# One decoder layer on one core: Pool's stores move between its roots, and SP takes the last wait

## The chip, the core and the metric

The kernel runs on one core of a Trainium2 chip as one program. A core has five engines, each with its own instruction queue: TensorE (PE in the profile), VectorE (DVE), ScalarE (ACT), GpSimd (POOL, also "Pool" below) and SyncE (SP), which here only issues DMAs. Engines wait for each other and for DMAs on semaphores. The metric is the device time of one execution in microseconds.

## What is computed

One decoder layer over 8 sequences of 256 tokens and width 128, with a context of 512 tokens each: self-attention, cross-attention with 16 heads, and a feed-forward part of 8 experts, each followed by a residual sum and a layer norm. Only the last part matters here:

```
routing_indices = jnp.argmax(einsum('sbh,eh->sbe', x, router_w), axis=-1)
for e in range(8):
    mask = (routing_indices == e)[..., None]
    xe = where(mask, x, 0)
    g, u = einsum('sbh,ih->sbi', xe, gate_w[e]), einsum('sbh,ih->sbi', xe, up_w[e])
    out = out + where(mask, einsum('sbi,hi->sbh', silu(g) * u, down_w[e]), 0)
x = layernorm(x + out)          # (x - mean) / sqrt(var + 1e-5)
```

## The kernel before

The program first runs both attentions, batch by batch, and scatters each token's row (its 128 values and its number) with an indirect DMA from Pool (line 882) into a table `slots` in HBM, sorted by expert. The order of all work is written out by hand, engine by engine; nothing is scheduled by a tool.

The function `experts` then works through the table in 23 tiles of 128 tokens (`NS` = 16 + 8 - 1), numbered 0 to 22, each tile with one expert's weights. For a tile, SP loads 128 rows (`xs`), and then

- PE turns the tile (`psXs`), ACT copies it out (`xsT`), PE makes the gate and up products (`psG`, `psU`, line 1316);
- ACT takes the silu (line 1390), DVE multiplies it with the up part (`hid`, line 1286), PE turns that (`psH`), ACT copies it out (`hidT`), PE brings it down (`psYs`);
- DVE adds the residual (`t`, line 1297), takes mean and variance (`st`, `mv`, lines 1299 and 1301) and adds epsilon (`ve`, line 1303);
- Pool raises `ve` to the power -0.5 (`rstd`, line 1419), called the root below;
- DVE applies mean and root (`y`, line 1290);
- Pool scatters the 128 rows of `y` to their places in the output with an indirect DMA (line 1423), called the store. Pool itself computes the DMA's descriptors; the profile's span of a store is that work, and the rows land later. Each store adds 16 to the semaphore `stored` when it has landed.

DVE's queue runs in turns: in turn s it does `hidden(s)`, then `normed(s - 3)` (the y of tile s-3), then `summed(s - 2)` (t, statistics and ve of tile s-2). So in one turn the y of a tile comes just ahead of the sum of the next. After turn 22 there is no `hidden` any more, and the last turns hold only y's and sums. `rstd3` and `t3` have three buffers, `y3` one for each tile.

Pool's queue in this stage holds 23 roots and 23 stores and nothing else. In the kernel before, root s stands ahead of store s-1, and behind the last store Pool waits until all 23 have landed (line 1426). SP's queue holds the loads of tiles 5 to 22 (line 1408), ends with them, and has no wait behind. At the end of the program (its closing line, 1435) every engine runs a DRAIN of its own pipeline, the others report to Pool, and Pool releases them.

Of the kernel before, what the change touches and what calls it, by code (L numbers as in the profile page):

```python
# [10 lines left out]
U32 = mybir.dt.uint32  # L11
ALU = mybir.AluOpType
# [184 lines left out]
def load_tile(sp, w, s, tile, landed):  # L197
    rows = w["slots"].rearrange("(s p) c -> p s c", p=P)
    sp.dma_start(w["experts_buffers"]["xs"][:, s, :], rows[:, bass.ds(tile, 1)].rearrange("p s c -> p (s c)")).then_inc(landed, 16)
# [1044 lines left out]
def experts(nc, ctx, w, io):  # L1244


    out = io["out"].rearrange("b s d -> (b s) d")
    NTOK, D = out.shape
    NT, NE, F = NTOK // P, w["gu"].shape[1], w["gu"].shape[2] // 2
    NS = NT + NE - 1  # L1250
# [3 lines left out]
    def sem(name):  # L1254
        return w["whole"].enter_context(nc.semaphore("x_" + name))

    def number_of(name, s):
        table, n = ("early", s) if s < EARLY else ("late", s - EARLY)
        return w["list"][table][name][0:1, n:n + 1]

    xs, xsT, silu, hid, hidT, t3, st3, mv3, ve3, rstd3, y3, half3, warm = (
        w["experts_buffers"][n] for n in ("xs", "xsT", "silu", "hid", "hidT", "t3", "st3", "mv3", "ve3", "rstd3", "y3", "half3", "warm"))
# [6 lines left out]
    RING = len(w["tile_in"])  # L1269
    tile_in = w["tile_in"]  # L1270
    stored = sem("rows_stored")
    xT_done, xT_taken, gu_done, silu_ready = (sem(n) for n in ("xs_turned", "xsT_ready", "gu_done", "silu_ready"))
    hid_ready, hT_done, hT_taken, y_done, t3_ready = (sem(n) for n in ("hid_ready", "hid_turned", "hidT_ready", "y_done", "t3_ready"))
    st3_ready, mv3_ready, ve3_ready, rstd3_ready, y3_ready = (
        sem(n) for n in ("st3_ready", "mv3_ready", "ve3_ready", "rstd3_ready", "y3_ready"))
# [3 lines left out]
    @block.vector  # L1279
    def _(dve):  # L1280
        V = nc.vector
        def hidden(s):
            dve.wait_ge(silu_ready, s + 1)
            if s >= 2:
                dve.wait_ge(hT_done, s - 1)
            V.tensor_tensor(hid[:, s % 2, 0:F], silu[:, s % 2, :], psU[:, s % 2, 0:F], ALU.mult).then_inc(hid_ready, 1)  # L1286

        def normed(s):
            dve.wait_ge(rstd3_ready, s + 1)
            V.tensor_scalar(y3[:, s], t3[:, s % 3], mv3[:, s % 3, 0:1], rstd3[:, s % 3:s % 3 + 1],  # L1290
                            ALU.subtract, ALU.mult).then_inc(y3_ready, 1)

        def summed(s):
            q = s % 3
            dve.wait_ge(y_done, s + 1)
            dve.wait_ge(tile_in[s % RING], 16 * (s // RING + 1))
            V.tensor_tensor(t3[:, q], psY[:, s % 2, 0:D], xs[:, s, 0:D], ALU.add).then_inc(t3_ready, 1)
            dve.wait_ge(t3_ready, s + 1)
            V.bn_stats(st3[:, s % 2], t3[:, q]).then_inc(st3_ready, 1)
            dve.wait_ge(st3_ready, s + 1)  # L1300
            V.bn_aggr(mv3[:, q], st3[:, s % 2]).then_inc(mv3_ready, 1)
            dve.wait_ge(mv3_ready, s + 1)
            V.tensor_scalar(ve3[:, q:q + 1], mv3[:, q, 1:2], LN_EPS, None, ALU.add).then_inc(ve3_ready, 1)  # L1303

        for s in range(NS + 4):
            if s < NS:
                hidden(s)
            if 0 <= s - 3 < NS:
                normed(s - 3)
            if 0 <= s - 2 < NS:  # L1310
                summed(s - 2)
# [87 lines left out]
    @block.sync  # L1399
    def _(sp):  # L1400
        sp.wait_ge(w["background_in"], 16 * len(w["background"]))
        sp.wait_ge(w["list_ready"], 2)
        sp.wait_ge(w["scattered"], 32 * NT // 2)
        for s in range(EARLY, NS):
            tile = sp.value_load(number_of("tile_at", s), min_val=0, max_val=w["list_end"])
            if s >= RING:
                sp.wait_ge(tile_in[s % RING], 16 * (s // RING))
            load_tile(sp, w, s, tile, tile_in[s % RING])

    @block.gpsimd  # L1410
    def _(pool):
        Q = nc.gpsimd
        Q.memset(half3[:], -0.5).then_inc(half_set, 1)
        pool.wait_ge(half_set, 1)
        for s in range(NS + 1):
            if s < NS:
                q = s % 3
                pool.wait_ge(ve3_ready, s + 1)
                Q.tensor_tensor(rstd3[:, q:q + 1], ve3[:, q:q + 1], half3[:], ALU.pow).then_inc(rstd3_ready, 1)  # L1419
            if s >= 1:  # L1420
                pool.wait_ge(y3_ready, s)
                pool.wait_ge(tile_in[(s - 1) % RING], 16 * ((s - 1) // RING + 1))
                Q.indirect_dma_start(out=out, out_offset=bass.IndirectOffsetOnAxis(ap=xs[:, s - 1, D:D + 1].bitcast(U32), axis=0),  # L1423
                                     in_=y3[:, s - 1, :], in_offset=None, bounds_check=NTOK - 1,
                                     oob_is_err=False).then_inc(stored, 16)
        pool.wait_ge(stored, 16 * NS)


def decoder_layer(nc, x, xT, ctxT, first_weights, weights, bias_rows, gate_up, down, out):
# [5 lines left out]
    with ExitStack() as whole:  # L1435
# [63 lines left out]
        with ExitStack() as ctx:  # L1499
            experts(nc, ctx, w, io)  # L1500
# [55 lines left out]
```

## Time and profile before

| | us |
|---|---|
| median of 3 runs | 301.12 |
| lowest and highest | 301.09, 303.07 |
| the profiled execution: its own time | 301.18 |
| the profiled execution: span from first to last instruction | 299.4 |
| experts' stage, first to last root | 241.4 to 291.4 |

The span is what the trace shows; the time of the same execution is 1.78 us longer. Sums are made against the profiled execution's own time.

The views read are: the busy share of each engine over the span; a table of busy time by stretches of the span; the timeline of single instructions, with their start, length and, in brackets, the idle time of the engine ahead of them and what ended it; and the list of instructions by source line, which alone shows queue instructions (POOLq, SPq) such as a test of a semaphore or a DRAIN. Times of the timeline are microseconds from the span's start.

### The profile page before, as it was taken

The page shows a single profiled execution, that of the slowest core. Times are in us where ns is not written, and L with a number is a line of the kernel's source. Part 1 is how long each engine was busy: PE and PEld are TensorE (multiplying, and loading weights), DVE is VectorE, ACT ScalarE, POOL GpSimd, SP SyncE. Part 2 cuts the span into 40 slices and gives each one's busy share as a digit, 9 for nine tenths or more (in the row PEclk, how much of TensorE's full clock was granted, in tenths as well). Part 3 has the DMA queues.
Part 4 walks back from the last instruction along what each step waited for, and adds up shares of the span by engine and source line. Part 5 has one row for each costly group of instructions (what it writes and reads, how often), then busy time and mean ns, then how long its engine had stood idle before and what let it go on. Part 6 is the DMA issues. An engine that isn't in the chain of part 4 may idle for free.

```text
span 299.4 us, 10411 instructions
## 1 busy us (share of the span) xinstructions
PE 252.9 (84%) x4102; PEld 167.9 (56%) x4102; DVE 173.9 (58%) x546; ACT 169.8 (57%) x250; POOL 120.6 (40%) x163
## 2 busy tenths in 40 slices
PE   0946699999999999999999989979433999999950
PEld 0735265466566576576587545434321587778740
DVE  0453444467867866866857865246645167766760
ACT  1220277887886886786786787977010254444520
POOL 9423350250281381381381281200202037676772
PEclk9995599999999999999999999999555599999995
DMA  7095349658769668668848668210550223000000
GB/s 218 24 128 97 118 83 141 205 166 143 221 171 163 213 172 146 221 169 144 240 146 146 173 170 143 93 36 5 135 147 24 54 65 83 23 22 23 22 18 6
DMA packets 33989, 35.31 MB, mean 118 GB/s; under 512 B 3970, under 2 KB 29317, under 8 KB 33937
## 3 DMA queue, kind: packets, MB, share of 16 engines
q1 hardware_dynamic: 30696, 30.56, 44.3%
q0 software_dynamic: 1248, 2.14, 2.7%
q10 hardware_dynamic: 1992, 1.90, 2.1%
q8 instruction: 35, 0.57, 0.9%
q14 instruction: 18, 0.14, 0.2%
HBM read 17.13 MB, written 9.52 MB: 89 GB/s over the span
## 4 chain that ended last, share of the span: by engine, by line
PE 56%; issue 14%; POOL 9%; DMA 8%; DVE 7%; ACT 3%; ACTq 1%; SPq 1%; POOLq 0%; DVEq 0%
PE psO L431 16%; PE psS L431 15%; PE psX L431 11%; PE psY L431 9%; POOL out L1423 8%; DMA xTb<-xT 2%; DMA oT<-outputs_and_sums 2%; DMA outputs_and_sums<-oS 2%; ACT p L598 2%; PE psG L1316 1%; DMA slots<-x2s,slot 1%; DVE rden L757 1%; DMA qst<-q_parts 1%; PE psU L1316 1%; DMA q_parts<-qsplit 1%
## 5 line engine op out<-in xcount | busy, mean ns | idle before, releaser
L598 ACT ACTIVATE p<-psS 128x1024 f32<-128x1024 f32 x128 | 127.1, 1024 | 45.7 <-PE psS L431 44.6
L431 PE MATMUL psO<-p,vaug 128*32 128x256 f32 x1024 | 81.8, 383 | 3.0 <-ACT p L598 1.8
L431 PE MATMUL psS<-qst,kst 128*32 128x512 bf16 x1024 | 81.6, 383 | 0.2 <-DMA qst<-q_parts 0.2
L431 PEld LDWEIGHTS psS<-qst,kst 128*32 128x32 bf16 x1024 | 32.2, 97 | 22.4 <-issue 1.0
L431 PEld LDWEIGHTS psO<-p,vaug 128*32 128x32 f32 x1024 | 30.3, 109 | 25.6 <-ACT p L598 13.1
L882 POOL DMA_INDIRECT slots<-x2s,slot x16 | 16.3, 1018 | 25.7 <-DVE slot L122 22.4
L1423 POOL DMA_INDIRECT out<-y,xs x23 | 23.9, 1039 | 5.4 <-issue 5.4
L1286 DVE TENSOR_TENSOR hid<-silu,psU 128x352 f32<-128x352 f32 x23 | 12.0, 521 | 21.0 <-ACT silu L1390 21.0
L1390 ACT ACTIVATE silu<-psG 128x352 f32<-128x352 f32 x23 | 10.7, 464 | 21.1 <-PE psU L1316 21.1
L1419 POOL TENSOR_TENSOR rstd<-ve,half 128x1 f32<-128x1 f32 x23 | 13.0, 567 | 23.3 <-DVE ve L1303 23.0
L1316 PE MATMUL psYs<-down_sb,hidT 128*128 x138 | 19.3, 276 | 1.3 <-ACT hidT L1397 1.3
L1316 PE MATMUL psG<-gu,xsT 128*128 x46 | 19.6, 510 | 1.0 <-ACT xsT L1381 1.0
L1316 PEld LDWEIGHTS psYs<-down_sb,hidT 128*128 128x128 f32 x138 | 17.3, 191 | 5.1 <-issue 4.9
L850 POOL TENSOR_TENSOR rstd<-ve,half 128x2 f32<-128x2 f32 x8 | 5.7, 707 | 34.7 <-DVE ve L653 34.7
L1316 PE MATMUL psU<-gu,xsT 128*128 x46 | 18.6, 488 | 0.0
L1397 ACT ACTIVATE hidT<-psH 128x384 f32<-128x384 f32 x23 | 11.3, 491 | 11.7 <-PE psH L1340 11.7
L872 POOL TENSOR_TENSOR rstd<-ve,half 128x2 f32<-128x2 f32 x8 | 5.7, 716 | 27.6 <-DVE ve L653 27.6
L757 DVE RECIPROCAL rden<-oT 128x256 f32<-128x256 f32 x7 | 12.2, 1747 | 7.0 <-DMA oT<-outputs_and_sums 7.0
L690 DVE TENSOR_REDUCE negmax<-psY 128x2 f32<-128x512 f32 x8 | 5.5, 691 | 17.0 <-PE psY L431 17.0
L431 PE MATMUL psY<-xTb,first_weights_sb 128*32 128x256 f32 (+1 forms) x100 | 8.3, 391 | 6.9 <-DMA xTb<-xT 6.9
L587 ACT ACTIVATE p<-psY,shift 128x256 f32<-128x256 f32 x16 | 7.4, 470 | 11.7 <-DVE shift L693 10.3
L828 POOL CAST qsplit<-qrest 128x256 bf16<-128x256 f32 x8 | 3.2, 397 | 25.2 <-DVE qrest L640 25.2
(183 smaller groups left out, 430.6 us busy)
## 6 DMA issues: line engine op xcount, KB each, us to landing
kst<-ksplit SPq DMA_DIRECT2D x64, 128.0 KB, 4.5
outputs_and_sums<-oS SPq DMA_DIRECT2D x7, 512.0 KB, 2.6
qst<-q_parts SPq DMA_DIRECT2D x30, 96.0 KB
gu<-gate_up SPq DMA_DIRECT2D x8, 352.0 KB, 4.6
ctxb<-ctxT SPq DMA_DIRECT2D x8, 256.0 KB, 3.8
oT<-outputs_and_sums SPq DMA_DIRECT2D x14, 128.0 KB
q_parts<-qsplit SPq DMA_DIRECT2D x8, 192.0 KB
xs<-slots SPq DMA_DIRECT2D x23, 66.0 KB, 1.8
```

What stands on the lines that cost most here:

```text
L431: return nc.tensor.matmul(out_, l, r, start=start, stop=stop, **k)
L587: last = nc.scalar.activation(p1[:, n, :], ps[bank_of["s1", i]][:, n * S:(n + 1) * S], ACT.Exp, scale=SCALE, bias=shift1[:, n:n + 1], accu ...
L598: nc.scalar.activation(p2[:, c % NP2, :], psS[:, c % 2, :], ACT.Exp, scale=SCALE, bias=-CEILING).then_inc(probs_ready, 1)
L757: V.reciprocal(rden[:], oT[:, 1]).then_inc(rden_ready, 1)
L850: Q.tensor_tensor(rstd1[:], ve1[:], half[:], ALU.pow).then_inc(rstd1_ready, 1)
L882: Q.indirect_dma_start(out=w["slots"], out_offset=bass.IndirectOffsetOnAxis(ap=r["slot"][:, n:n + 1], axis=0), in_=x2s[:, n, :], in_offset ...
L1286: V.tensor_tensor(hid[:, s % 2, 0:F], silu[:, s % 2, :], psU[:, s % 2, 0:F], ALU.mult).then_inc(hid_ready, 1)
L1316: return nc.tensor.matmul(out_, l, r, start=start, stop=stop)
L1390: nc.scalar.activation(silu[:, s % 2, :], psG[:, s % 2, 0:F], ACT.Silu).then_inc(silu_ready, 1)
L1397: nc.scalar.activation(hidT[:, (s - 1) % 2].rearrange("p n t -> p (n t)"), psH[:, 0:FC * P], ACT.Identity).then_inc(hT_taken, 1)
L1419: Q.tensor_tensor(rstd3[:, q:q + 1], ve3[:, q:q + 1], half3[:], ALU.pow).then_inc(rstd3_ready, 1)
L1423: Q.indirect_dma_start(out=out, out_offset=bass.IndirectOffsetOnAxis(ap=xs[:, s - 1, D:D + 1].bitcast(U32), axis=0), in_=y3[:, s - 1, :], ...
```

## The change

Pool's two kinds of work become two small functions, and their order changes: root 0, store 0, root 1, store 1, and so on, so that store s stands between root s and root s+1. Before, store s stood behind root s+1. The wait for all 23 stores leaves Pool's queue and stands at the end of SP's. The instructions themselves are the same.

```diff
@@ def experts, SP's queue @@
             load_tile(sp, w, s, tile, tile_in[s % RING])
+        sp.wait_ge(stored, 16 * NS)

@@ def experts, Pool's queue @@
         pool.wait_ge(half_set, 1)
-        for s in range(NS + 1):
-            if s < NS:
-                q = s % 3
-                pool.wait_ge(ve3_ready, s + 1)
-                Q.tensor_tensor(rstd3[:, q:q + 1], ve3[:, q:q + 1], half3[:], ALU.pow).then_inc(rstd3_ready, 1)
-            if s >= 1:
-                pool.wait_ge(y3_ready, s)
-                pool.wait_ge(tile_in[(s - 1) % RING], 16 * ((s - 1) // RING + 1))
-                Q.indirect_dma_start(out=out, out_offset=..., in_=y3[:, s - 1, :], ...).then_inc(stored, 16)
-        pool.wait_ge(stored, 16 * NS)
+
+        def root(s):
+            q = s % 3
+            pool.wait_ge(ve3_ready, s + 1)
+            Q.tensor_tensor(rstd3[:, q:q + 1], ve3[:, q:q + 1], half3[:], ALU.pow).then_inc(rstd3_ready, 1)
+
+        def store(s):
+            pool.wait_ge(y3_ready, s + 1)
+            pool.wait_ge(tile_in[s % RING], 16 * (s // RING + 1))
+            Q.indirect_dma_start(out=out, out_offset=..., in_=y3[:, s, :], ...).then_inc(stored, 16)
+
+        root(0)
+        for s in range(NS):
+            store(s)
+            if s + 1 < NS:
+                root(s + 1)
```

Pool's queue at the start of the stage, before. The names in brackets are the semaphores that an instruction waits for: `x_ve3_ready` counts variances, `x_y3_ready` counts y's.

```order
L1419 TENSOR_TENSOR rstd<-ve,half 128x1 [waits x_ve3_ready,x_half_set]
L1419 TENSOR_TENSOR rstd<-ve,half 128x1 [waits x_ve3_ready]
L1423 DMA out<-y,xs 2048x128 [waits x_tile_in0,x_y3_ready]
L1419 TENSOR_TENSOR rstd<-ve,half 128x1 [waits x_ve3_ready]
L1423 DMA out<-y,xs 2048x128 [waits x_tile_in1,x_y3_ready]
```

The same place in the change:

```order
L1420 TENSOR_TENSOR rstd<-ve,half 128x1 [waits x_ve3_ready,x_half_set]
L1425 DMA out<-y,xs 2048x128 [waits x_tile_in0,x_y3_ready]
L1420 TENSOR_TENSOR rstd<-ve,half 128x1 [waits x_ve3_ready]
L1425 DMA out<-y,xs 2048x128 [waits x_tile_in1,x_y3_ready]
L1420 TENSOR_TENSOR rstd<-ve,half 128x1 [waits x_ve3_ready]
```

The store of tile 0 stood behind the root of tile 1 and stands ahead of it now; so for every tile.

Pool's queue at the end of the program, before:

```order
L1419 TENSOR_TENSOR rstd<-ve,half 128x1 [waits x_ve3_ready]
L1423 DMA out<-y,xs 2048x128 [waits x_tile_in4,x_y3_ready]
L1419 TENSOR_TENSOR rstd<-ve,half 128x1 [waits x_ve3_ready]
L1423 DMA out<-y,xs 2048x128 [waits x_tile_in5,x_y3_ready]
L1423 DMA out<-y,xs 2048x128 [waits x_tile_in6,x_y3_ready]
L1435 UNCONDITIONAL_BRANCH [waits x_rows_stored]
```

The same place in the change:

```order
L1420 TENSOR_TENSOR rstd<-ve,half 128x1 [waits x_ve3_ready]
L1425 DMA out<-y,xs 2048x128 [waits x_tile_in5,x_y3_ready]
L1420 TENSOR_TENSOR rstd<-ve,half 128x1 [waits x_ve3_ready]
L1425 DMA out<-y,xs 2048x128 [waits x_tile_in6,x_y3_ready]
L1442 UNCONDITIONAL_BRANCH
```

The last two stores stood next to each other and have the last root between them now, and the closing branch of Pool waits for nothing. SP's queue ends so in the change, where its branch waited for nothing before:

```order
L199 ISA [waits x_tile_in6]
L199 DMA xs<-slots 128x132
L1442 UNCONDITIONAL_BRANCH [waits x_rows_stored]
```

The wait for all stores is SP's now.

## Rows read from the trace of the kernel before

**Rows 1.** The page's first part: busy time, share of the span, instructions of each engine
```profile
PE 252.9 (84%) x4102; PEld 167.9 (56%) x4102; DVE 173.9 (58%) x546; ACT 169.8 (57%) x250; POOL 120.6 (40%) x163
```

**Rows 2.** Stretches: length, busy us of PE, PEld, DVE, ACT, POOL, clock, DMA share, GB/s
```profile
261.00:263.30 2.30, 2.30 (x16) 1.83 (x15) 1.61 (x7) 1.12 (x3) 1.91 (x3) 1.00 0.08 23
...
294.60:299.40 4.80, 0.00 (x0) 0.00 (x0) 0.00 (x0) 0.00 (x0) 0.00 (x0) 0.50 0.01 0
```

**Rows 3.** Timeline (start, length, engine, line, instruction, idle before), tile 0's y
```profile
242.53 0.34 DVE L1290 TENSOR_SCALAR y<-t,mv,rstd 128x128 f32<-128x128 f32 x1
```

**Rows 4.** Timeline, one tile of the steady part: a root and a hidden product
```profile
273.73 0.57 POOL L1419 TENSOR_TENSOR rstd<-ve,half 128x1 f32<-128x1 f32 x1 [0.48 <-DVE ve L1303]
...
274.22 0.52 DVE L1286 TENSOR_TENSOR hid<-silu,psU 128x352 f32<-128x352 f32 x1 [0.58 <-ACT silu L1390]
```

**Rows 5.** Timeline, DVE and POOL after the last hidden product
```profile
286.13 0.34 DVE L1290 TENSOR_SCALAR y<-t,mv,rstd 128x128 f32<-128x128 f32 x1
...
288.10 0.34 DVE L1290 TENSOR_SCALAR y<-t,mv,rstd 128x128 f32<-128x128 f32 x1 [0.69 <-POOL rstd L1419]
...
290.07 0.35 DVE L1290 TENSOR_SCALAR y<-t,mv,rstd 128x128 f32<-128x128 f32 x1 [0.69 <-POOL rstd L1419]
290.25 1.07 POOL L1423 DMA_INDIRECT out<-y,xs  x1 [0.22 <-issue]
...
291.20 0.15 DVE L1303 TENSOR_SCALAR ve<-mv 128x1 f32<-128x1 f32 x1
291.44 0.57 POOL L1419 TENSOR_TENSOR rstd<-ve,half 128x1 f32<-128x1 f32 x1
292.05 0.35 DVE L1290 TENSOR_SCALAR y<-t,mv,rstd 128x128 f32<-128x128 f32 x1 [0.69 <-POOL rstd L1419]
...
293.60 0.98 POOL L1423 DMA_INDIRECT out<-y,xs  x1 [0.30 <-issue]
```

**Rows 6.** Instructions of the closing line: durations ns min/median/max, first and last start
```profile
L1435 POOLq EVENT_SEMAPHORE  x2: 17/17/17, 299.2 to 299.3; - x2
L1435 SPq DRAIN  x1: 130/130/130, 252.2 to 252.2; - x1
...
L1435 POOLq COMPARE_BRANCH  x1: 38/38/38, 295.7 to 295.7; - x1
L1435 POOLq DRAIN  x1: 3257/3257/3257, 295.9 to 295.9; - x1
```

**Rows 7.** Instructions of the program's opening line: Pool's drain
```profile
L1548 POOLq DRAIN  x1: 169/169/169, 0.3 to 0.3; - x1
```

**Rows 8.** Timeline: the scatters to slots that followed their cast at once
```profile
189.25 0.17 DVE L122 CAST slot<-slot_f 128x2 uint32<-128x2 f32 x1
...
189.71 1.06 POOL L882 DMA_INDIRECT slots<-x2s,slot  x1 [7.07 <-DVE slot L122]
...
211.13 0.17 DVE L122 CAST slot<-slot_f 128x2 uint32<-128x2 f32 x1
...
211.59 1.03 POOL L882 DMA_INDIRECT slots<-x2s,slot  x1 [9.05 <-DVE slot L122]
...
225.54 0.17 DVE L122 CAST slot<-slot_f 128x2 uint32<-128x2 f32 x1
...
226.49 1.03 POOL L882 DMA_INDIRECT slots<-x2s,slot  x1 [6.29 <-DVE slot L122]
```

**Rows 9.** Instructions of the stores' line: the MOVE ahead of each
```profile
L1423 POOLq MOVE  x23: 29/29/35, 243.9 to 292.4; - x23
```

**Rows 10.** The page's costliest groups: the stores (busy us, mean ns, idle before)
```profile
L1423 POOL DMA_INDIRECT out<-y,xs x23 | 23.9, 1039 | 5.4 <-issue 5.4
```

**Rows 11.** Timeline of POOL: an instruction right behind a scatter's descriptors
```profile
109.48 0.96 POOL L882 DMA_INDIRECT slots<-x2s,slot  x1 [0.31 <-issue]
110.46 0.62 POOL L841 TENSOR_TENSOR sq<-qsplit 128x256 bf16<-128x256 bf16 x1
```

**Rows 12.** Timeline of POOL: the one late store of the steady part
```profile
261.06 1.08 POOL L1423 DMA_INDIRECT out<-y,xs  x1 [0.53 <-issue]
```

More of the change, by code:

```diff
@@ L1414, in _ @@
         pool.wait_ge(half_set, 1)
-        for s in range(NS + 1):
-            if s < NS:
-                q = s % 3
-                pool.wait_ge(ve3_ready, s + 1)
-                Q.tensor_tensor(rstd3[:, q:q + 1], ve3[:, q:q + 1], half3[:], ALU.pow).then_inc(rstd3_ready, 1)
-            if s >= 1:
-                pool.wait_ge(y3_ready, s)
-                pool.wait_ge(tile_in[(s - 1) % RING], 16 * ((s - 1) // RING + 1))
-                Q.indirect_dma_start(out=out, out_offset=bass.IndirectOffsetOnAxis(ap=xs[:, s - 1, D:D + 1].bitcast(U32), axis=0),
-                                     in_=y3[:, s - 1, :], in_offset=None, bounds_check=NTOK - 1,
-                                     oob_is_err=False).then_inc(stored, 16)
-        pool.wait_ge(stored, 16 * NS)
+        def root(s):
[5 more added lines that the diff above has]
+            pool.wait_ge(tile_in[s % RING], 16 * (s // RING + 1))
+            Q.indirect_dma_start(out=out, out_offset=bass.IndirectOffsetOnAxis(ap=xs[:, s, D:D + 1].bitcast(U32), axis=0),
+                                 in_=y3[:, s, :], in_offset=None, bounds_check=NTOK - 1,
+                                 oob_is_err=False).then_inc(stored, 16)
+        root(0)
[3 more added lines that the diff above has]
+                root(s + 1)
 def decoder_layer(nc, x, xT, ctxT, first_weights, weights, bias_rows, gate_up, down, out):
```

## The prediction, made before the result was known

> **What bounds the kernel now.** I read the share of busy time first. TensorE leads with 84% of the span [rows 1], but the change touches only the experts' stage, so the table by stretches comes next. In one tile of its steady part PE is busy 2.30 of 2.30 us, and after 294.60 no engine is busy at all [rows 2]. So there are three regimes: a steady part set by PE, a run-out of the last tiles after PE's last gate and up products, and an end in which nothing computes.
>
> The steady period comes from the first y and the last one that still follows a "hidden" instruction: 286.13 - 242.53 = 43.60 us over 19 tiles, 2.295 us each [rows 3, 5]. The chain of waits walks through POOL in this stage, since it steps to the instruction before on the same engine where it finds no other releaser. It isn't the bound there: each root waits 0.48 us for VectorE's variance with Pool idle [rows 4].
>
> In the run-out the y's start 1.97 us apart (286.13, 288.10, 290.07, 292.05), each released by its root [rows 5]. The loop is y, sum, statistics, variance, root.
>
> Last, the queue instructions of the program's closing line. Pool's test of the store count passes at 295.7, then Pool's DRAIN takes 3257 ns from 295.9, and at 299.2 to 299.3 the closing semaphores end the program [rows 6]. SP's own drain took 130 ns and ran at 252.2. Pool's drain therefore stands whole behind the last store.
>
> **The change at the end.** Pool no longer waits for the stores, so its DRAIN can follow the descriptors of store 22. Those end at 293.60 + 0.98 = 294.58 [rows 5], and the drain began at 295.9: 1.3 us of waiting ahead of it. I take the 3.26 us as a length that doesn't depend on what came before, because it was paid although every store had long landed. Gain: 1.3 us. SP takes over the wait. Nothing is queued behind it: its last instruction before the end was the drain at 252.2 [rows 6], so it idles from there on. It is released when the rows land, 295.7 - 293.60 = 2.1 us after the store's start, and needs about 0.13 us of drain, well within Pool's 3.26. Two rows bound the drain: nothing gained if it can't end until 3.26 us after the landing, and nearly all of it gained if it is like Pool's drain at the start of the program, 169 ns [rows 7]. I stay near the first kind of reading, a fixed length, as that row had no DMA before it.
>
> The Trainium skill (VectorE: DVE Perf Modes, section "The DRAIN you can't avoid") speaks of drains at a program's start and end as boilerplate of about 12 ns on all engines. By it the move of the wait would gain some 0 us and the sum below would be +0.7. The trace disagrees for Pool, with 3257 ns.
>
> **The change in the loop.** Before, Pool runs root s, then store s-1. Store 20 starts at 290.25 and its y ended at 288.10 + 0.34 = 288.44, 1.8 us earlier [rows 5]: the data are never what a store waits for. Now store s stands between root s and root s+1. It needs y s, and y s needs root s. That makes a ring, root s, y s, store s, root s+1, with no other tile's work in it. Its length:
> - root end to y start: 0.04 (291.44 + 0.57 to 292.05) [rows 5]
> - y: 0.34 [rows 5]
> - y end to store start. No store waited for its y before, except behind another store. The nearest are the scatters to `slots`, which start on a VectorE cast: 189.25 + 0.17 to 189.71 and 211.13 + 0.17 to 211.59 are 0.29 us each, and a third, 225.54 + 0.17 to 226.49, is 0.78 [rows 8]. In the out-store a MOVE of 29 ns stands between wait and DMA [rows 9], so 0.32. I take the two that agree; 0.28 and 0.78 are the ends.
> - descriptors: 1.03, that of the scatters which started on an idle Pool [rows 8]; the out-stores' mean is 1.04 [rows 10], and 1.07 in the run-out [rows 5]
> - descriptors' end to the next instruction that needs nothing: 0.02 (109.48 + 0.96 to 110.46) [rows 11]. The 0.12 from 290.25 + 1.07 to 291.44 [rows 5] is an upper end, but there the root waited for the variance too, which ended at 291.35.
> - root: 0.57 [rows 5]
>
> Sum 0.04 + 0.34 + 0.32 + 1.03 + 0.02 + 0.57 = 2.32 us. The variance that root s+1 also needs is ready 1.28 us after y's start (290.07 to 291.20 + 0.15) [rows 5], before the store ends at 1.69, so it doesn't count.
>
> So in the steady part 2.32 replaces 2.295: 19 x 0.025 = +0.48 us, hidden from PE (hid waits 0.58 us for silu with VectorE idle [rows 4], and the y's fall behind by less than that). In the run-out 2.32 replaces 1.97: 3 x 0.35 = +1.04. Then y 22 starts at 242.53 + 22 x 2.32 = 293.57 instead of 292.05, +1.52. Store 22 no longer stands behind store 21: it starts 0.35 + 0.32 after y's start, at 294.24, where it started 1.55 after. Against 293.60 that is +0.64. Its descriptors take 1.03 instead of 0.98 as second of a pair, so they end at 295.27, +0.69.
>
> Moved work that costs nothing: 23 roots and 23 stores are issued as before, on the same queue; the waits for `tile_in` had long been met; SP's tile loads stand ahead of its new wait.
>
> **Sum:** +0.69 - 1.3 = -0.6 us. The profiled execution took 301.18, so 300.6 by it; the median is 301.12, 0.06 lower. I predict **300.5 us**. The two terms nearly cancel: a ring of 2.35 us (22 x C = 294.58 + 1.3 - 1.03 - 0.67 - 242.53 = 51.65) is break-even. Own range: with 0.28 and no gap the ring is 2.26, below the steady period; y 22 starts at 286.13 + 3 x 2.26 = 292.91, the last descriptors end at 294.57, and all 1.3 us are won: 299.8. With 1.07 it is 2.36, +1.6 - 1.3: 301.4.
>
> **Rivals.**
> 1. Slower: the ring is longer than I make it. With 0.12 ahead of the root and 1.07 for the descriptors it is 2.47, y 22 starts at 296.87, and the last descriptors end 4.0 us later than before; less 1.3, 303.8. Halfway, at 2.40, it is 302.3. It decides above 2.35. For it: the steady period and my sum are 0.02 apart, and every hundredth costs 0.22 us. Against it: the 0.12 has another cause. One store in the steady part came 0.53 us after its root instead of 0.22 [rows 12], so single slips are real, and now they would not be absorbed.
> 2. Pool's drain isn't free to start: it ends 3.26 us after the landing whoever waits. Then only the loop's cost is left, 294.24 + 2.1 = 296.3 against 295.7: 301.7.
> 3. The drain is short when it follows work directly (169 ns [rows 7]). Then SP's wait is the end: landing 296.3, 0.2 from its test to its drain, 0.13 for that and 0.2 for the closing semaphores, about 296.9 against 299.4: 298.7.
> 4. A lock between VectorE and Pool: the third scatter waited 0.78 us while VectorE ran four small instructions [rows 8]. The ring would be 0.49 longer, 2.81, and the kernel near 312. Against it: the gaps ahead of all 23 out-stores sum to 5.4 us, 0.23 each [rows 10], beside the same VectorE instructions.
>
> For rival 4 the Trainium skill has a mechanism (SBUF — State Buffer, "Who interferes with whom"): a VectorE instruction with two SBUF inputs contends with a GpSimd one that reads SBUF. Behind y stands the sum t, with one input in PSUM; by that rule it doesn't contend. The trace agrees so far as the out-stores' mean is 1.04 us beside t.
>
> **Chances.** Forecast 0.54, rival 1 0.17, rival 2 0.17, rival 3 0.06, rival 4 0.03, nothing moves at all (the end is set outside both) 0.03. The range 299.2 to 302.6 leaves out rival 3, rival 4 and the upper half of rival 1, 0.18. 1% is 3.0 us, about what a measurement of this kernel tells from no change. Faster than 298.1 needs rival 3 with a ring that costs nothing: 0.02. Slower than 304.1 needs rival 4 or a ring over 2.48: 0.05. The rest, 0.93, is within 1%.
>
> **What would show it.** y starts 2.32 us apart all through, the last near 293.6; each store about 0.32 us behind its y's end; root right behind the store's descriptors, no longer waiting for the variance; Pool's drain starting by 295.3 with 3.26 us; SP's test passing near 296.3, before the drain's end. Wrong would be y's at 2.40 or more apart, or a drain that starts early and ends no earlier than 3.2 us after the landing.

## The result, and the profile after

The changed kernel takes **312.19 us** (median of 4 runs, 310.19 to 313.76) against 301.11 us before; the ratio is 1.0326, 95% interval 1.0281 to 1.0372. It is slower by 11.1 us, and the forecast of 300.5 and its range, 299.2 to 302.6, were wrong. The profiled execution took 311.2 us with a span of 309.4.

The page's shares hardly tell of it: PE does the same work and is at 83% instead of 84%, and POOL is busy for the same 120.6 us.

```profile
span 309.4 us, 10411 instructions
...
PE 258.0 (83%) x4102; PEld 166.6 (54%) x4102; DVE 174.3 (56%) x546; ACT 169.7 (55%) x250; POOL 120.6 (39%) x163
```

The groups tell more (busy us, mean ns, idle time ahead). The stores answer to [rows 10]: as many, as long, but with 27.9 us of idle time ahead of them, all ended by y, where there were 5.4. The y's now wait 24.6 us for roots.

```profile
L1425 POOL DMA_INDIRECT out<-y,xs x23 | 23.8, 1034 | 27.9 <-DVE y L1290 27.9
L1290 DVE TENSOR_SCALAR y<-t,mv,rstd 128x128 f32<-128x128 f32 x23 | 8.0, 346 | 24.6 <-POOL rstd L1420 24.6
```

The timeline of the last tiles answers to [rows 5]. Each y starts 2.82 us after the one before, where it was 1.97 in the run-out. From the end of the last y, 303.71 + 0.35, to the last store, 304.87, pass 0.81 us, though VectorE computes nothing any more.

```profile
300.89 0.35 DVE L1290 TENSOR_SCALAR y<-t,mv,rstd 128x128 f32<-128x128 f32 x1 [1.54 <-POOL rstd L1420]
...
302.04 1.03 POOL L1425 DMA_INDIRECT out<-y,xs  x1 [1.19 <-DVE y L1290]
303.11 0.57 POOL L1420 TENSOR_TENSOR rstd<-ve,half 128x1 f32<-128x1 f32 x1
303.71 0.35 DVE L1290 TENSOR_SCALAR y<-t,mv,rstd 128x128 f32<-128x128 f32 x1 [1.55 <-POOL rstd L1420]
304.87 1.03 POOL L1425 DMA_INDIRECT out<-y,xs  x1 [1.19 <-DVE y L1290]
```

The same period holds in the steady part. The chain of waits (start, length, what; "issue" is time in which nothing visible is waited for) shows one full ring, and where its time lies: y 0.36, then a MOVE of 0.03 on Pool's queue, then 0.74 of issue, then the store's descriptors (0.18 + 0.88) and the root 0.58.

```profile
264.16 0.36 DVE y L1290
264.52 0.02 issue
264.55 0.03 POOLq L1425
264.58 0.74 issue
265.32 0.18 POOL out L1425
265.50 0.88 issue
266.38 0.58 POOL rstd L1420
```

The closing line answers to [rows 6]. Pool's drain now begins at 304.6, beside the descriptors of the last store, and ends with 304.6 + 4.53 = 309.2, which is 3.26 us after those descriptors' end at 305.9. SP's test of the store count passes at 307.0, long before.

```profile
L1442 POOLq DRAIN  x1: 4532/4532/4532, 304.6 to 304.6; - x1
L1442 SPq COMPARE_BRANCH  x1: 32/32/32, 307.0 to 307.0; - x1
```

For what follows one number is steadier than the medians: the time from the start of the first y to the end of the span. The kernel before varied between 299.1 and 306.8 us over the later runs, while in the traces the part from the first y on repeats within 0.02 us (55.54 and 55.55 for one kernel that was traced twice, 55.97 and 55.95 for another); the scatter lies ahead of it (the first y starts between 241.3 and 245.3 in the traces). By this number the change cost 67.87 - 56.84 = 11.03 us. All times of the table are in us.

| profiled execution | first to last y | last store starts (from first y) | descriptors' end to end of span | first y to end |
|---|---|---|---|---|
| before | 49.51 | 51.07 | 4.80 | 56.84 |
| changed | 62.19 | 63.34 | 3.49 | 67.87 |
| only the wait moved | 49.51 | 51.07 | 3.50 | 55.54 |
| only the order changed | 62.20 | 63.35 | 4.79 | 69.18 |
| changed, register | 50.80 | 51.44 | 3.50 | 55.97 |
| changed, register, waits swapped | 62.19 | 63.33 | 3.50 | 67.86 |
| changed, no root | 48.24 | 49.38 | 3.49 | 53.86 |
| only the wait moved, early drain | 49.51 | 51.07 | 2.34 | 54.39 |
| only the wait moved, four drains | 50.04 | 51.60 | 1.64 | 54.22 |

### The profile page after: what moved, and what is told of

The parts are those of the page before. It is cut to its first block, busy times and chain, and to the rows that moved or that the text cites. A ratio compares the mean times of both kernels' runs of the same rounds, so it can differ in the third digit from the quotient of the medians.

```text
span 309.4 us, 10411 instructions
## 1 busy us (share of the span) xinstructions
PE 258.0 (83%) x4102; PEld 166.6 (54%) x4102; DVE 174.3 (56%) x546; ACT 169.7 (55%) x250; POOL 120.6 (39%) x163
## 4 chain that ended last, share of the span: by engine, by line
PE 54%; issue 16%; DVE 9%; DMA 8%; POOL 6%; ACT 2%; ACTq 1%; POOLq 1%; SPq 1%; DVEq 0%
PE psO L431 16%; PE psS L431 15%; PE psX L431 10%; PE psY L431 9%; POOL rstd L1420 4%; DVE y L1290 3%; DMA outputs_and_sums<-oS 2%; DMA xTb<-xT 2%; DMA oT<-outputs_and_sums 2%; ACT p L598 2%; PE psG L1316 2%; POOL out L1425 1%; DMA slots<-x2s,slot 1%; PE psU L1316 1%; DVE rden L757 1%
## 5 line engine op out<-in xcount | busy, mean ns | idle before, releaser
L431 PE MATMUL psO<-p,vaug 128*32 128x256 f32 x1024 | 80.3, 382 | 3.0 <-ACT p L598 1.8
L431 PE MATMUL psS<-qst,kst 128*32 128x512 bf16 x1024 | 80.1, 383 | 0.4 <-DMA qst<-q_parts 0.4
L431 PEld LDWEIGHTS psS<-qst,kst 128*32 128x32 bf16 x1024 | 31.4, 97 | 23.1 <-issue 1.2
L431 PEld LDWEIGHTS psO<-p,vaug 128*32 128x32 f32 x1024 | 29.2, 109 | 25.2 <-ACT p L598 12.4
L1425 POOL DMA_INDIRECT out<-y,xs x23 | 23.8, 1034 | 27.9 <-DVE y L1290 27.9
L1316 PE MATMUL psYs<-down_sb,hidT 128*128 x138 | 21.2, 291 | 2.7 <-DVE t L1297 2.6
L1290 DVE TENSOR_SCALAR y<-t,mv,rstd 128x128 f32<-128x128 f32 x23 | 8.0, 346 | 24.6 <-POOL rstd L1420 24.6
```

The costliest lines, as they stand in the source:

```text
L431: return nc.tensor.matmul(out_, l, r, start=start, stop=stop, **k)
L1316: return nc.tensor.matmul(out_, l, r, start=start, stop=stop)
```

## Experiments

### The two halves of the change

Only the wait for the stores moves:

```diff
             load_tile(sp, w, s, tile, tile_in[s % RING])
+        sp.wait_ge(stored, 16 * NS)
...
-        pool.wait_ge(stored, 16 * NS)
```

> The order of Pool's work as before the change; only the wait for all stores moves from Pool to SP. Theory: Pool's last drain lasts 3.26 us from the end of the last store's descriptors, whoever waits for the landing, and started 1.3 us late before. Expected: 301.1 - 1.3 = 299.8 us, the drain ending 3.26 us after the last descriptors. Rival (the drain ends no earlier than 3.2 us after the landing): 301.1. Rival (the drain is short when it follows work directly): about 298.4.

Measured 301.48 us against 302.52 for the kernel before on the same chip, ratio 0.9964 (0.9926 to 1.0001), which alone doesn't tell the two apart. The same kernel once more:

> Only the wait moved to SP, once more, with more rounds. By the traces it should be 1.3 us below the kernel before (ratio 0.9957).

Measured 300.89, ratio 0.9952 (0.9922 to 0.9982): a small gain, clear of one. First y to end fell by 1.30 us. In the first of the two traces the last descriptors end at 296.33 + 0.98 = 297.31 and the drain, from 295.7 with 4.88, at 300.6: 3.26 us later again.

```profile
L1435 POOLq DRAIN  x1: 4884/4884/4884, 295.7 to 295.7; - x1
L1435 SPq COMPARE_BRANCH  x1: 33/33/33, 298.4 to 298.4; - x1
```

Only the order changes, and Pool keeps the wait:

```diff
-        sp.wait_ge(stored, 16 * NS)
...
             if s + 1 < NS:
                 root(s + 1)
+        pool.wait_ge(stored, 16 * NS)
```

> Only the order of Pool's work changes (store s between root s and root s+1); the wait for all stores stays with Pool. Theory: the order costs the ring root, y, store, root of 2.83 us a tile, and the moved wait gave back 1.3 us, so without it 312.2 + 1.3 = 313.5 us. Rival (the moved wait itself did the damage, the order little): near 301.7 us, y's 2.3 us apart.

Measured 314.35 us, ratio 1.0417 (1.0359 to 1.0475); first y to end 69.18. So the order costs 12.34 us (69.18 - 56.84) and the wait's move gives back 1.30, or 69.18 - 67.87 = 1.31 beside the new order. They simply add.

### What the 0.81 us between y and store are

Three readings were open: a lock between VectorE and Pool; the MOVE; or, third, that Pool's queue must first get a DMA ready, which it can do beside other work only if no wait stops it ahead of the DMA. The store's row bound, `NTOK - 1`, is what the MOVE loads. With it in a register once, no MOVE stands in the loop:

```diff
         pool.wait_ge(half_set, 1)
+        last_token = pool.alloc_register("last_token")
+        pool.reg_mov(last_token, NTOK - 1)
...
-                                 in_=y3[:, s, :], in_offset=None, bounds_check=NTOK - 1,
+                                 in_=y3[:, s, :], in_offset=None, bounds_check=last_token,
```

> The changed kernel, but the bound of the store's row numbers is put into a register once, ahead of the loop, so that no MOVE stands between the wait for y and the store. Theory (Pool's sequencer takes some 0.7 us to get a DMA ready, from the point at which it reaches it; it did that beside the root before, and does it behind the wait now because the wait sits on the MOVE): the wait then sits on the DMA itself, y end to store start falls from 0.82 to 0.29 us, the ring from 2.83 to 2.33 us, and the time to 312.2 - 22 x 0.5 = 301.2 us, near 300.5. Rival (a lock between VectorE's sum and statistics and the descriptors): no change, 312.2 us. Rival (the MOVE's own 29 ns count, nothing else): 311.5 us.

Measured 301.01 us, ratio 0.9972 (0.9936 to 1.0009): 11 us are gone with a register. Repeated:

> The changed order with the register and SP's wait, once more, with more rounds. By the traces (first y to the end 55.97 us against 55.54 with only the wait moved and 56.85 before) it should be 0.9 us below the kernel before and 0.4 us above the one with only the wait moved.

Measured 301.77, ratio 0.9976 (0.994 to 1.0011). Its interval and that of the kernel with only the wait moved overlap; in the traces it ends 0.4 us later (55.97 and 55.95 against 55.54 and 55.55). In its timeline the store starts 0.29 us after its y (263.44 + 0.35 to 264.08), and the y's are 2.31 us apart on average (2.32 here).

```profile
263.44 0.35 DVE L1290 TENSOR_SCALAR y<-t,mv,rstd 128x128 f32<-128x128 f32 x1
...
264.08 1.03 POOL L1427 DMA_INDIRECT out<-y,xs  x1 [0.67 <-DVE y L1290]
...
265.15 0.57 POOL L1422 TENSOR_TENSOR rstd<-ve,half 128x1 f32<-128x1 f32 x1
...
265.76 0.35 DVE L1290 TENSOR_SCALAR y<-t,mv,rstd 128x128 f32<-128x128 f32 x1
```

That leaves the MOVE itself, or the register, as the cause. In the next kernel there is no MOVE either, and the same two waits are written in the other order:

```diff
-            pool.wait_ge(y3_ready, s + 1)
             pool.wait_ge(tile_in[s % RING], 16 * (s // RING + 1))
+            pool.wait_ge(y3_ready, s + 1)
```

> As the run with the register, but the two waits of a store are written in the other order, so that the wait for y becomes an instruction of its own ahead of the DMA and the DMA carries the wait for its input tile, which is long met. No MOVE in the loop. Theory (a sequencer held by a wait can't get the DMA ready): y end to store start is 0.75 to 0.82 us again, the ring 2.8 us, 311 to 312 us. Rival (the register operand or the MOVE was the cost, not the place of the wait): 301.2 us as with the register.

Measured 312.55 us, ratio 1.0337 (1.0287 to 1.0387). Two lines swapped cost 11 us. The first wait written rides on the DMA; the second becomes an instruction of its own ahead of it. The list by line shows that instruction in the kernel with the register (first line), where its last start, 292.5, is ahead of the last y, and here (second line), where it waits for y. Behind them the last y and store of this kernel:

```profile
L1426 POOLq EVENT_SEMAPHORE  x23: 17/17/17, 241.4 to 292.5; - x23
...
L1426 POOLq EVENT_SEMAPHORE  x23: 17/17/17, 244.7 to 306.9; - x23
```

```profile
306.53 0.35 DVE L1290 TENSOR_SCALAR y<-t,mv,rstd 128x128 f32<-128x128 f32 x1 [1.53 <-POOL rstd L1422]
307.66 1.03 POOL L1427 DMA_INDIRECT out<-y,xs  x1 [1.17 <-DVE y L1290]
```

The wait ends at 306.9, as y does (306.88), and the store starts 0.78 us after y: 0.79 in nearly all tiles, 0.01 to 0.02 less than with the MOVE. So it is the place of the wait. The lock falls as well: VectorE's work beside the stores is the same with 0.29 and with 0.79, and behind the last y it computes nothing.

The Trainium skill (Perfetto Trace Analysis, section "DMA Instruction — SWDGE (GPSIMD)") draws the same order: the sequencer first decodes such an instruction and pushes it into a wait queue, and the wait for its semaphores is served there. The trace agrees: 0.29 us with the wait on the DMA, 0.79 to 0.81 with a wait ahead of it.

### Whether a late store costs anything by itself

Here the root is taken out of the ring. The power of -0.5 is left out: VectorE writes variance plus epsilon where the root would stand, and Pool only stores. The MOVE stays.

```diff
-            V.tensor_scalar(ve3[:, q:q + 1], mv3[:, q, 1:2], LN_EPS, None, ALU.add).then_inc(ve3_ready, 1)
+            V.tensor_scalar(rstd3[:, q:q + 1], mv3[:, q, 1:2], LN_EPS, None, ALU.add).then_inc(rstd3_ready, 1)
...
-        root(0)
         for s in range(NS):
             store(s)
-            if s + 1 < NS:
-                root(s + 1)
```

> The changed kernel with no root: Pool only stores, and VectorE writes variance plus epsilon where the root would stand (the power of -0.5 is left out, so the normed rows are not the reference's). The store's late start behind its y stays. Theory (0.81 us between y and store cost time only because root s+1 queues behind store s): y's are 2.295 us apart in the steady part and about 1.35 us in the run-out, the gap is still 0.81 us, and the end comes about 2.3 us earlier than with only the wait moved: near 298 us. Rival (late stores cost by themselves): above 305 us.

Measured 299.57 us, ratio 0.9887 (0.9859 to 0.9915). The gap between y and store is still 0.79 to 0.86 us, and the steady y's are 43.59 / 19 = 2.294 apart, as before.

```profile
285.40 0.34 DVE L1290 TENSOR_SCALAR y<-t,mv,rstd 128x128 f32<-128x128 f32 x1
...
286.53 0.98 POOL L1420 DMA_INDIRECT out<-y,xs  x1 [1.31 <-DVE y L1290]
...
287.69 0.34 DVE L1290 TENSOR_SCALAR y<-t,mv,rstd 128x128 f32<-128x128 f32 x1
```

First y to end is 53.86, 1.7 below the kernel with only the wait moved; I had expected 2.3, and the last tile's sum waits 0.52 us for PE instead. In the loop a late store alone costs nothing. It cost because the next root stood behind it.

### What the last drain consists of

Two drains stand in Pool's idle time ahead of the first root, with the old order and SP's wait:

```diff
         pool.wait_ge(half_set, 1)
+        pool.drain()
+        pool.drain()
```

> The kernel before with the wait moved to SP, and two drains one after the other in Pool's idle time ahead of the first root (from 229 to 241 us of the span). Theory (the last drain's 3.26 us are what any drain of Pool costs once there were indirect DMAs, whether or not they have landed): the first of the two takes about 3.3 us, the second too, and the last one again ends 3.26 us after the last descriptors. Rival (a drain tidies up what the DMAs since the last drain left, in proportion): the first takes longer than the last, the second about 0.17 us, and the last one gets shorter than 3.26 us after the descriptors' end.

One execution, 300.56 us. The first took 3715 ns, the second 34, and the last ended at 294.8 + 3.73 = 298.5, 2.11 us after the descriptors (296.41) instead of 3.26. The theory that a drain has a fixed length fell.

```profile
L1416 POOLq DRAIN  x1: 3715/3715/3715, 230.3 to 230.3; - x1
L1417 POOLq DRAIN  x1: 34/34/34, 234.0 to 234.0; - x1
...
L1437 POOLq DRAIN  x1: 3733/3733/3733, 294.8 to 294.8; - x1
```

(The three lines are from the lists of three source lines of this kernel.) Then, with the same old order and SP's wait, one drain right behind root 12 (`if s == 12: pool.drain()`), in one execution of 300.48 us:

> Only the wait moved to SP, the old order, and one drain behind root 12. Theory (length goes with the number of DMAs since the last drain): it stands behind 16 scatters and 11 stores and takes 2.4 us, the last one covers 12 stores and ends 1.3 us after the last descriptors. Rival (the drain's length goes with the time or with the landing of the last DMA alone): the same 3.3 us for both.

```profile
L1422 POOLq DRAIN  x1: 2914/2914/2914, 270.8 to 270.8; - x1
```

It starts beside root 12 and ends at 273.68, 2.30 us after the root's end, behind 27 DMAs. The last one, with 12 DMAs, ended 1.66 us after the descriptors; I had expected 1.3. And four drains, ahead of the first root and behind roots 6, 12 and 18:

> Only the wait moved to SP, the old order, and four drains of Pool in its idle time: ahead of the first root and behind roots 6, 12 and 18. Theory (a drain of Pool takes about 0.5 us and 0.07 us for each indirect DMA since the last drain: 39 DMAs took 3.26 us, 23 took 2.12): the drains in the loop take about 1 us each and are absorbed by Pool's idle time, the last one covers 6 stores, 0.9 us after the descriptors or the landing if that is later, and first y to the end is 53.5 us (55.54 with only the wait moved): 2.0 us below that kernel and 3.3 below the kernel before. Rival (a drain in the loop holds the next store and root back more than it saves): 55.5 us or more.

Measured 299.94 us, ratio 0.991 (0.9883 to 0.9936), first y to end 54.22; I had expected 53.5.

```profile
L1423 POOLq DRAIN  x3: 1102/1174/1174, 256.7 to 284.2; - x3
```

Less the 0.61 us in which they run beside a root (256.69 to 257.30), the drains behind 5 and 6 stores take 0.49 and 0.56 us. With 2.30 for 27 and 3.26 for 39 [rows 6] that is close to one line: about 0.08 us for each indirect DMA since the last drain, and 0.1 more. The length doesn't go with time, as drains 13.8 us apart took 0.56 and one 25 us behind the last took 0.49, nor with Pool's other work: in the kernel with no root Pool does 23 roots less, and the drain still ended 3.26 us after the last descriptors (294.46 to 297.72).

The line is not the whole account, though. The last drains are longer than it: with 6, 12 and 23 DMAs they end 1.41, 1.66 and 2.11 us after the descriptors, where it gives 0.6, 1.1 and 1.9. A second bound may be the landing of the rows, 1.1 us after the last descriptors' end (304.87 + 1.03 to SP's test at 307.0 in the changed kernel). The drains ahead of the first root fit that: they took 1.92 us in this kernel and 3.65 to 3.72 in two others, but in all three ended about 0.7 us after the last scatter had landed, 2.3 us after its start here and 4.1 us there. The drains behind 5 and 6 stores ended 1.53 and 1.60 us after the last descriptors, so the landing may have set them too, and only the 2.30 and the 3.26 are surely longer than it. No run separates the two bounds for few DMAs, and why 1.41 and not 1.2 stays open.

The drains in the loop cost most of what they save: the y's slip by 0.53 us, and the last drain ends 0.70 us sooner after the descriptors than behind 23 stores.

One early drain alone gets nearly as far. This kernel has the first of the two `pool.drain()` lines above and no other:

> Only the wait moved to SP, the old order, and one drain of Pool ahead of the first root. Theory: the last drain then covers 23 stores and ends 2.1 us after the last descriptors instead of 3.26, so 1.15 us below the kernel with only the wait moved and 2.45 below the kernel before (ratio 0.992).

Measured **299.87 us**, ratio 0.9912 (0.9885 to 0.9939), the best of all kernels that compute the whole layer, together with the four drains; 54.39 from first y to end, 1.15 below the kernel with only the wait moved. By the ratios it is faster than the kernel before by 0.9%; its interval and that of the kernel with only the wait moved still overlap (0.9922 to 0.9982), so the 1.15 us rest on the traces.

## Why the prediction was wrong, point by point

- **The end: right, for its size.** 1.3 us were forecast for the wait's move and 1.30 measured, alone and inside the change. SP's wait cost nothing. That the 3.26 us are a fixed length was wrong: the drain gets shorter with fewer DMAs since the last one. Both kernels have 39, so it did not show here; that the wrong reason cost nothing is luck. The reason given for it was weak as well: the last store had not "long landed", as its landing was seen only 0.2 us before the drain (295.7 and 295.9 [rows 6]).
- **The ring: its shape was right, and so were five of its six terms.** Root to y 0.03, y 0.35, descriptors 1.03, descriptors to root 0.03, root 0.57; forecast 0.04, 0.34, 1.03, 0.02, 0.57. With the store's start at 0.29 the ring ran at 50.80 / 22 = 2.31 us, where 2.32 was forecast.
- **The step that failed: "y end to store start", 0.32 forecast, 0.81 measured.** Through the 22 rings it is worth 11 us: 22 x 2.827 = 62.19 instead of 49.51 gives +12.68, the last store's start nearer to its y -0.41, its longer descriptors +0.05, the drain -1.30, together +11.0.
- **Where it failed.** Three scatters were at hand [rows 8]: 0.29, 0.29 and 0.78, and I took the two that agree. The third was the one like the store. A list by line of the kernel before shows eight waits ahead of the scatters: seven took 0.04 us, and the one from 220.9 took 4.88. It ends at 225.8, just behind the cast of rows 8. In the source the last scatters, and no others, have one more wait written first (`filled_up`). As with the swapped lines, the first one rides on the DMA, and the wait for the cast's result goes ahead. That is a wait as an instruction of its own, ahead of its DMA, and the 0.78 us follow.

```profile
L880 POOLq EVENT_SEMAPHORE  x8: 42/43/4880, 84.3 to 220.9; - x8
```

- **I read the 0.22 us between root and store as all that a store needs** after what releases it. The chain of waits of the kernel before has it otherwise: from the start of the root, as the queue turns to the store, 0.74 us of issue pass until it starts. The root's 0.57 covered most of them.

```profile
271.44 0.04 POOL rstd L1419
271.48 0.74 issue
272.22 1.03 POOL out L1423
```

- **The MOVE was counted with its 29 ns** [rows 9]. Its cost is where it stands: the wait for y sits on it, and the DMA behind it can't be got ready.
- **Rival 4 had the size (2.81 us a ring, near 312) and the wrong cause.** It got 0.03 because the out-stores' gaps were regular before, and they were so because each store's preparation was hidden beside a root. The run with the swapped waits and the last store show no lock. Rivals 1 to 3 did not occur: the 0.12 ahead of a root was the variance's, as argued, and the drain neither waited longer nor vanished. Rival 1's 2.47 is a slip of 0.01: 2.32 with 0.10 and 0.04 more is 2.46, which puts its end at 303.6.
- **Boilerplate drains.** The Trainium skill (VectorE: DVE Perf Modes, "The DRAIN you can't avoid") gives them about 12 ns on every engine. In the traces SP's closing drain took 13 ns in the changed kernel, but a drain of Pool came near only directly behind another: 34 ns. Behind indirect DMAs it took 0.5 to 3.7 us beyond the work that it ran beside.

## What to carry to other kernels

Before an instruction is moved, ask what its queue does for it ahead of its start and beside which work; behind a wait that stands alone, or on a helper instruction such as a MOVE, that time comes after the release. Of several waits ahead of a DMA, the one that ends last belongs first in the source, as the swapped lines showed. The latency from release to start must be read from rows with the same kind of wait, and where three rows give two values, the difference has to be found, not outvoted. An order in which two instructions of one engine enclose work of another makes a ring, and every tenth of a microsecond in it counts once for each turn.

## What the runs showed of the hardware

- Pool takes about 0.74 us to get an indirect DMA ready from the point at which its queue reaches it, and starts it 0.29 us after the release if only the DMA itself waits.
- Of two waits written ahead of a DMA, the first rode on the next instruction and the second became an instruction of its own; which one is the late one was worth 11 us here.
- A drain of Pool took longer the more indirect DMAs Pool had issued since the last one: 2.30 us behind 27 and 3.26 behind 39, 34 ns directly behind another drain. Behind 5 and 6 it took 0.49 and 0.56 us, ending 0.4 to 0.5 us after the rows had landed, if they landed 1.1 us behind the descriptors (an estimate); whether the count or the landing set these is not shown.
